# A decoder of six layers on one core: values matmuls in groups of eight heads into a whole bank

### What is the reference?

```python
def _mha(s, t, kv_w, q_w, o_w, o_b, mask):         # H = 16 heads, D = 64 wide
    k, v = jnp.split(s @ kv_w, 2, axis=-1)
    q = t @ q_w
    k, v, q = (_heads(k), _heads(v), _heads(q))
    scores = jnp.einsum('bhqd,bhkd->bhqk', q, k) * D ** (-0.5)
    scores = jnp.where(mask[:, None] == 0, jnp.float32(-1000000000.0), scores)
    attn = jax.nn.softmax(scores, axis=-1)
    o = jnp.einsum('bhqk,bhkd->bhqd', attn, v)      # the values matmuls
    return o.transpose(0, 2, 1, 3).reshape(t.shape[0], t.shape[1], H * D) @ o_w + o_b

def step(t, p):                                     # six of them, one after another
    tn = _ln(t, norm_g, norm_b)
    t = _mha(tn, tn, skv, sq, sow, sob, tgt_mask) + t       # self attention, 128 keys
    tn = _ln(t, norm_g, norm_b)
    t = _mha(src, tn, ckv, cq, cow, cob, src_mask) + t      # cross attention, 120 keys
    tn = _ln(t, pg, pb)
    return t + (jax.nn.relu(tn @ w1 + b1) @ w2 + b2), None
```

### What does the change do?

Eight heads of values matmuls write one whole bank (512 columns) and are copied out at once, where four wrote half a bank. Two rounds take the place of four in each attention, with one semaphore a round; the orders of the engines are drawn up anew around them. One of the copies that VectorE made goes, with the third round of the self attention. `take_pT` is unchanged in size, but waits for the round of eight that last read its buffer.

```diff
-                    def sa_outputs(g):
-                        need(pT_ready[g], sa_now)
-                        need(v_ready[g // 2], sa_now)
-                        need(oT_ready[(g - 1) % NG], sa_now if g else sa_now - 1)
-                        for j in range(GH):
-                            h, half = g * GH + j, j % 2
+                    def sa_outputs(i):
+                        need(pT_ready[2 * i], sa_now)
+                        need(pT_ready[2 * i + 1], sa_now)
+                        need(v_ready[i], sa_now)
+                        need(oT_ready[1 - i], sa_now if i else sa_now - 1)
+                        for j in range(2 * GH):
+                            h, half = 2 * i * GH + j, j % 2
                             last = nc.tensor.matmul(pv_b[half * D:(half + 1) * D, (j // 2) * S:(j // 2 + 1) * S],
-                                                    v[:, h * D:(h + 1) * D], pT[g % 2][:, j, :], start=True, stop=True)
-                        last.then_inc(pv_done[g], 1)
+                                                    v[:, h * D:(h + 1) * D], pT[j // GH][:, j % GH, :], start=True, stop=True)
+                        last.then_inc(pv_done[i], 1)
...
-                    def ca_outputs(g):
-                        need(cpT_ready[g], ca_now)
+                    def ca_outputs(i):
+                        need(cpT_ready[2 * i], ca_now)
+                        need(cpT_ready[2 * i + 1], ca_now)
...
-                        pairs = c_pT[g % 2][:, :, :].rearrange("k (j e) q -> k j e q", e=2)
-                        for half in range(2):
-                            last = nc.tensor.matmul(cpv_b[half * D:(half + 1) * D, 0:2 * S], ctx_vals[:, :],
-                                                    pairs[:, :, half, :], start=True, stop=True)
-                        last.then_inc(cpv_done[g], 1)
+                        for g in range(2):
+                            pairs = c_pT[g][:, :, :].rearrange("k (j e) q -> k j e q", e=2)
+                            for half in range(2):
+                                last = nc.tensor.matmul(cpv_b[half * D:(half + 1) * D, 2 * g * S:2 * (g + 1) * S], ctx_vals[:, :],
+                                                        pairs[:, :, half, :], start=True, stop=True)
+                        last.then_inc(cpv_done[i], 1)
...
                     if run_sa:
                         sa_scores(3)
-                        sa_outputs(0)
                         sa_values(1)
...
                     if run_sa:
                         sa_values(2)
-                        sa_outputs(1)
+                        sa_outputs(0)
...
                     if run_ca:
                         ca_values(0)
-                    if run_sa:
-                        sa_outputs(2)
                     if run_qkv:
                         query(1)
...
                     if run_sa:
-                        sa_outputs(3)
+                        sa_outputs(1)
+                    if run_ca:
+                        ca_values(1)
+                    if run_sa:
+                        sa_project()
                     if run_ca:
                         ca_outputs(0)
-                        ca_values(1)
-                    if run_sa:
-                        sa_project()
-                    if run_ca:
-                        ca_outputs(1)
                         ca_values(2)
                     if run_qkv:
                         key(1)
                         query(0)
                     if run_ca:
-                        ca_outputs(2)
                         ca_values(3)
                     if run_qkv:
                         value(1)
                         value(0)
                     if run_ca:
-                        ca_outputs(3)
+                        ca_outputs(1)
...
-                    need(users[(g - 2) % NG], now if g >= 2 else now - 1)
+                    need(users[(g // 2 - 1) % 2], now if g >= 2 else now - 1)
                     copy(pT[g % 2][:, :, :], bank[0:rows, :].rearrange("p (j q) -> p j q", j=GH)).then_inc(ready[g], 1)
...
-                    copy(oT[:, 2 * g:2 * g + 2, :], bank[:, 0:2 * S].rearrange("p (j q) -> p j q", j=2)).then_inc(ready[g], 1)
+                    copy(oT[:, 4 * i:4 * i + 4, :], bank[:, :].rearrange("p (j q) -> p j q", j=4)).then_inc(ready[i], 1)
```

More of the change, by code:

```diff
@@ L769, in decoder @@
         sa_mask_set, ca_mask_set, keys_set, vals_set = (sem(k) for k in ("sa_mask_set", "ca_mask_set", "keys_set", "vals_set"))
-        sc_done, masked_done, exp_done, part_done, probs_ready, pt_done, pT_ready, pv_done, oT_ready = (
+        sc_done, masked_done, exp_done, part_done, probs_ready, pt_done, pT_ready = (
             group_sems(f"sa_{k}") for k in ("scores_done", "masked_done", "exp_done", "part_done", "probs_ready",
-                                            "probs_turned", "pT_ready", "pv_done", "oT_ready"))
-        csc_done, cmasked_done, cexp_done, cpart_done, cprobs_ready, cpt_done, cpT_ready, cpv_done, coT_ready = (
+                                            "probs_turned", "pT_ready"))
+        csc_done, cmasked_done, cexp_done, cpart_done, cprobs_ready, cpt_done, cpT_ready = (
             group_sems(f"ca_{k}") for k in ("scores_done", "masked_done", "exp_done", "part_done", "probs_ready",
-                                            "probs_turned", "pT_ready", "pv_done", "oT_ready"))
+                                            "probs_turned", "pT_ready"))
         q_done, k_done, v_done, q_ready, v_ready = (
@@ L781, in decoder @@
             [sem(f"ca_{k}{i}") for i in range(2)] for k in ("q_done", "q_high_ready", "q_ready"))
+        pv_done, oT_ready, cpv_done, coT_ready = (
+            [sem(f"{k}{i}") for i in range(2)] for k in ("sa_pv_done", "sa_oT_ready", "ca_pv_done", "ca_oT_ready"))
         o_done, co_done = sem("sa_o_done"), sem("ca_o_done")
@@ L1045, in ca_values @@
                         last.then_inc(cpt_done[g], 1)
-                    def ca_outputs(g):
-                        need(cpT_ready[g], ca_now)
+                    def ca_outputs(i):
+                        need(cpT_ready[2 * i], ca_now)
+                        need(cpT_ready[2 * i + 1], ca_now)
                         need(vals_set, ca_now)
-                        if g == 0 and run_ff:
+                        if i == 0 and run_ff:
                             need(ff.tnT_ready, ff_now)
-                        need(coT_ready[(g - 1) % NG], ca_now if g else ca_now - 1)
-                        pairs = c_pT[g % 2][:, :, :].rearrange("k (j e) q -> k j e q", e=2)
-                        for half in range(2):
-                            last = nc.tensor.matmul(cpv_b[half * D:(half + 1) * D, 0:2 * S], ctx_vals[:, :],
-                                                    pairs[:, :, half, :], start=True, stop=True)
-                        last.then_inc(cpv_done[g], 1)
+                        need(coT_ready[1 - i], ca_now if i else ca_now - 1)
+                        for g in range(2):
[4 more added lines that the diff above has]
+                        last.then_inc(cpv_done[i], 1)
                     def out_projection(oT, oT_ready, wo, loaded, now, i, name, done):
@@ L1105, in body @@
                     if run_ff:
-                        turn(ff, ff_now, cpv_b, coT_ready[NG - 1])
+                        turn(ff, ff_now, cpv_b, coT_ready[1])
                     if run_sa:
@@ L1140, in body @@
                     if run_sa:
-                        sa_outputs(3)
+                        sa_outputs(1)
                     if run_ca:
-                        ca_outputs(0)
                         ca_values(1)
@@ L1147, in body @@
                     if run_ca:
-                        ca_outputs(1)
+                        ca_outputs(0)
                         ca_values(2)
@@ L1170, in take_pT, with take_oT @@
                     need(turned[g], now)
-                    need(users[(g - 2) % NG], now if g >= 2 else now - 1)
+                    need(users[(g // 2 - 1) % 2], now if g >= 2 else now - 1)
                     copy(pT[g % 2][:, :, :], bank[0:rows, :].rearrange("p (j q) -> p j q", j=GH)).then_inc(ready[g], 1)
-                def take_oT(g, now, done, bank, oT, projected, ready):
-                    need(done[g], now)
+                def take_oT(i, now, done, bank, oT, projected, ready):
+                    need(done[i], now)
                     need(projected, now - 1)
-                    copy(oT[:, 2 * g:2 * g + 2, :], bank[:, 0:2 * S].rearrange("p (j q) -> p j q", j=2)).then_inc(ready[g], 1)
+                    copy(oT[:, 4 * i:4 * i + 4, :], bank[:, :].rearrange("p (j q) -> p j q", j=4)).then_inc(ready[i], 1)
                 def take_ca_query(i):
@@ L1204, in take_value @@
                     need(v_done[i], qkv_now)
-                    need(pv_done[2 * i + 1], qkv_now - 1)
+                    need(pv_done[i], qkv_now - 1)
```

(15 more changed lines are left out.)

### What did one profiled run look like?

One profiled execution on the slowest core, in us unless ns is written; L12 is line 12 of the kernel. 1 busy time (PEld: TensorE's weight loads), 2 busy tenths in 40 slices (PEclk: granted clock), 3 DMA queues, 4 the chain that ended last, 5 costly groups with the idle time before them and its releaser, 6 DMA issues. The chain is left out here.

```text
span 2934.2 us, 77376 instructions
## 1 busy us (share of the span) xinstructions
PE 2868.0 (98%) x22096; PEld 2345.2 (80%) x22096; DVE 2021.9 (69%) x9789; ACT 2124.2 (72%) x8121; POOL 1326.2 (45%) x2155
## 2 busy tenths in 40 slices
PE   7699999999999999999999999999999999999997
PEld 5578888888888888888888888888888888888876
DVE  4476767767676777767677776767777676767764
ACT  2377777777777777777777777777777777777773
POOL 2344444444444444444444444444444444444441
PEclk9899999999999999999999999999999999999997
DMA  6400000100000010000000000010000010000000
GB/s 151 108 2 0 0 0 0 37 16 0 0 0 0 21 31 0 0 0 0 21 31 0 0 0 0 0 42 11 0 0 0 0 37 16 0 0 0 0 0 15
DMA packets 55345, 39.60 MB, mean 13 GB/s; under 512 B 20140, under 2 KB 49940, under 8 KB 55316
## 3 DMA queue, kind: packets, MB, share of 16 engines
q1 hardware_dynamic: 55236, 38.75, 4.7%
q10 hardware_dynamic: 80, 0.49, 0.1%
HBM read 31.89 MB, written 1.05 MB: 11 GB/s over the span
## 5 line engine op out<-in xcount | busy, mean ns | idle before, releaser
L1329 POOL TENSOR_TENSOR L_c_probs<-L_c_probs,L_c_part 128x480 f32<-128x480 f32 x384 | 378.9, 987 | 590.3 <-DVE L_c_part L1466 590.3
L1238 ACT ACTIVATE L_probs<-L_masked,L_least 128x128 f32<-128x128 f32 x1536 | 597.8, 390 | 58.0 <-DVE L_least L1446 49.5
L1238 ACT ACTIVATE L_c_probs<-L_c_masked,L_c_least 128x120 f32<-128x120 f32 x1536 | 583.1, 385 | 3.2 <-DVE L_c_least L1446 3.1
L1329 POOL TENSOR_TENSOR L_probs<-L_probs,L_part 128x512 f32<-128x512 f32 x384 | 399.1, 1039 | 291.7 <-DVE L_part L1466 291.7
L999 PE MATMUL bank<-L_kT,L_qT 128*128 128x256 f32 x1536 | 413.0, 391 | 3.9 <-DVE L_least L1446 3.8
L1446 DVE CUSTOM_DVE_ANT_0 L_masked<-bank,L_sa_mask_now 128x128 f32<-128x128 f32 x1536 | 352.0, 283 | 85.9 <-PE bank L999 83.5
L1446 DVE CUSTOM_DVE_ANT_0 L_c_masked<-bank,L_ca_mask_now 128x120 f32<-128x120 f32 x1536 | 337.4, 274 | 78.1 <-PE bank L1011 75.1
L1412 DVE COPY L_kT<-bank 64x512 f32<-64x512 f32 x384 | 264.5, 689 | 151.2 <-PE bank L966 145.1
L999 PEld LDWEIGHTS bank<-L_kT,L_qT 128*128 128x128 f32 x1536 | 262.1, 190 | 66.7 <-issue 39.5
L1238 ACT ACTIVATION_READ_ACCUMULATOR L_c_probs<-L_c_masked,L_c_least 128x1 f32 x1536 | 293.7, 191 | 0.0
L1238 ACT ACTIVATION_READ_ACCUMULATOR L_probs<-L_masked,L_least 128x1 f32 x1536 | 287.0, 187 | 0.0
(11 more groups left out here) (177 smaller groups left out, 6270.1 us busy)
## 6 DMA issues: line engine op xcount, KB each, us to landing
comb_q<-in_caqT SPq DMA_DIRECT2D x6, 512.0 KB, 4.9
comb_o<-in_L_xattn_ca_ow SPq DMA_DIRECT2D x6, 512.0 KB, 5.7
L_wk<-in_sa_k SPq DMA_DIRECT2D x6, 512.0 KB, 3.2
L_wq<-in_L_xattn_sa_q SPq DMA_DIRECT2D x6, 512.0 KB, 4.3
L_wv<-in_sa_v SPq DMA_DIRECT2D x6, 512.0 KB, 5.7
L_sa_wo<-in_L_xattn_sa_ow SPq DMA_DIRECT2D x6, 512.0 KB, 3.3
L_cq<-L_cq_all SPq DMA_DIRECT2D x6, 512.0 KB, 2.9
L_co<-L_co_all SPq DMA_DIRECT2D x6, 512.0 KB, 2.9
```

The costliest lines, as they stand in the source:

```text
L1238: last = nc.scalar.activation(probs[g % 2][:, j, :], masked[g % 2][:, j, :], ACT.Exp, bias=least[:, h:h + 1], scale=-1.0, accum_out=total[ ...
L1329: nc.gpsimd.tensor_tensor(probs[g % 2][:, :, :], probs[g % 2][:, :, :], bcast(part[:, g * GH:(g + 1) * GH], [S, GH, w]), ALU.mult).then_in ...
```

### How fast was the old version?

| | before |
|---|---|
| measured, median of three (lowest to highest) | 2940.33 us (2934.49 to 2940.45) |
| span of the profiled execution | 2934.2 us |
| TensorE matmuls, busy | 2868.0 us (98%) |
| TensorE weight loads, busy | 2345.2 us (80%) |
| ScalarE, busy | 2124.2 us (72%) |
| VectorE, busy | 2021.9 us (69%) |
| GpSimd, busy | 1326.2 us (45%) |
| mean granted TensorE clock | 0.990 of full speed |

### Faster or slower?

Slower: a run takes 3.2% more time than it did.

The kernel with the change takes 3031.38 us (median; 3027.49 to 3037.17), against 2940.38 us for the kernel before in the same comparison: a ratio of 1.0321, with a 95% interval of 1.0303 to 1.0339. That is 91 us more, or 0.95 us in each of the 96 steps. Between the transposes of the cross attention's z the trace shows 28.55 us per step before and 29.50 us after.

The account below looks back on a forecast made before the run. TensorE, busy 98%, bounds the kernel; 1.3 us of waits less 0.75 us saved, taken as 0.4 to 0.6 us a step, 40 to 55 us over 96 steps, lower part taken: 2975 us, between 2930 and 3005.

Parts of the forecast that it names:

- The price of a run: Values matmuls on TensorE: starting and ending a group costs about 0.25 us; seven runs per step become four, 0.75 us less.
- Four of the waits: Waits on TensorE opened by the removed groups: about 0.35, 0.4, 0.4 and 0.15 us, together 1.3 us a step.
- Query: Query projection, without the third values group ahead, waits about 0.35 us for the layer norm's output from ScalarE.
- Output projection: After the last self values only one group of transposes covers a 512-column copy of 0.597 us: a wait of about 0.4 us.
- Values projection: It waits for the key copies, 1.41 us after the keys' end, behind a now shorter queue: about 0.4 us.
- The transpose of z: The third copy of transposed probabilities now waits for all eight heads: about 0.15 us more.
- the list of waits: Waits that the removed filler groups open on TensorE: query, output projection, values projection, third copy of transposed probabilities; 1.3 us together.
- The way to the other side: ScalarE's fewer copies and VectorE's missing one let their chains run ahead; half the waits appear, 2930 us; faster had 0.14.

### Why the kernel became slower, and where the prediction was wrong

The forecast was "slower", 2975 us within 2930 to 3005; the kernel took 3031.38 us. The direction held, and so did the kind of mechanism, waits that open where filler was taken away; the size did not: 35 us were forecast, 91 came.

**The main cause.** The short groups of values matmuls were filler in TensorE's queue. Without them TensorE reaches five places before what it waits for is ready: the weight loads there show 171 us of idle time (16 us before), where merging saved three starts and ends of a run of values matmuls per step, 0.26 us each, 75 us in all. With the short groups back at their places and only the 512-column copies kept, the kernel took 2929.3 us; with ten superfluous transposes a step put into four of the gaps, 104 us of work, the changed kernel took 3031.97 us, as without them.

**The price of a run was right.** The prediction took 0.25 us for the start and end of a run of 64-wide values matmuls, from the distances of starts; the trace after shows 0.26 us, with sixteen records as with eight. The Trainium skill, in "TensorEngine Tiling (Array Packing)", section "Key Properties", says that a change of tiling mode drains TensorE, and of the tile alone does not. The trace agrees: before the change, the cross values directly behind self values followed after 0.49 us, where other work followed after 0.59 us.

**Four of the waits were named; three were sized about right, the fourth too small.** A wait is measured here as the distance beyond the transposes or scores ahead of it. To it comes the restart, which the prediction had at nothing: behind a wait the next kind of work starts later behind the waiting one (the output projection took 1.99 us to the next start in place of 1.88); behind the query this did not show. Query: 0.35 us forecast, 0.28 measured. Output projection: 0.4 forecast; 0.27 and 0.11 for the restart. Values projection: 0.4 forecast; 0.34 and 0.10 for the restart. The transpose of z, behind the third copy of transposed probabilities: 0.15 forecast; 0.24 and 0.03 for the restart.

**The step that failed: the list of waits.** The prediction listed the waits that the missing groups would open, four of them, and put everything else at nothing. It left out the down projection of the feed-forward part, which waits for a bank: VectorE reads the second half of the cross query from that bank. Before, the first values group stood ahead of the down projection, with one group of transposes and one of scores between, and the projection started 0.43 us after that read had ended (1501.64 against 1501.21 us). Without the group TensorE comes 0.84 us sooner: in the run with the down projection in a free bank it starts 7.06 us behind the start of the cross query's projection, where it was 7.90 us before (0.1 us of this is a shorter wait for the feed-forward's z, below). The read ends 7.37 us behind that same start in the changed kernel, so TensorE has to wait for it. The down projection's start went from 1.17 us behind the second transposes to 1.57, and by 0.08 us more to its successor: 0.5 us a step. With the down projection in a free bank the kernel took 2995.14 us, so 36 of the 91 us were this wait; the rest of its gap comes back as a wait for GpSimd's division. The Trainium skill, in "Perfetto Trace Analysis", section "Optimization Strategy", says of a gap that repeats on the engine that should be saturated that it "can mean there isn't enough SBUF/PSUM for the next tile to be allocated (buffer count, tile sizes)". The trace agrees for this one, 42.8 us in 94 gaps, and the run with another bank shows it. Two more gaps are waits for a bank: the values projection waits until the keys have been copied out of the bank that it writes, and the transpose of z until the third copy of transposed probabilities has been made, which itself waits for the values matmuls that read its buffer. The query and the output projection wait for data.

**The sum was then shaded the wrong way.** The forecast's own terms, 1.3 us of waits less 0.75 us saved, make 0.55 us a step, 53 us and 2993 us. The prediction rounded them to 40 to 55 us and then took 35 us, below even that; it names no term that would be smaller. Measured, waits of 1.9 us less 0.78 us saved, and 0.1 us less waiting for the feed-forward's z (below), make about 1.0, near the 0.95 us that a step took longer. The down projection's wait, 0.48 us, is more than the whole difference of 0.4 us to the forecast's terms.

**The way to the other side did not come.** It was that ScalarE's and VectorE's shorter work would halve the waits. Those engines did get 52 and 45 us less work, but what four of the waits end on, three copies and the norm's output, is released by TensorE's own matmuls a moment before (the timeline names TensorE as the releaser of each), so it could not run ahead. The fifth, VectorE's reading of the down projection's bank, came 0.1 us sooner behind the cross query's projection than before (7.37 in place of 7.47 us), and TensorE 0.84 us sooner. With the change in the self attention alone the kernel lost 1.4%, with it in the cross attention alone 0.95%.

### What carries over to other kernels?

Where a saturated engine works through a fixed queue, a short group may be worth more as filler than it costs: before merging or moving it, list for each piece of work behind it every semaphore that it needs, the release of the bank that it writes as well as the data that it reads, and compare when each comes with the new start. Merging the copies and keeping the matmuls where they stood gave the only gain here (0.34%); whether merged groups at other places in the queue would gain was not tried. A busy share says nothing of slack by itself: 98% was shown by the kernel at 2940 us and by the one at 3032 us with work that nobody needed.

### What did the runs show that was not expected?

The kernel with merged copies alone came out 10 us faster, although TensorE set its pace before and its own matmuls are unchanged. The gain sits in one place: the wait of the transpose for the feed-forward's z is 26.2 us in 92 gaps where it was 36.2 us in 94, 0.285 in place of 0.385 us each, and a step is 28.45 us in place of 28.55. The rows, of the kernel before and of the one with merged copies alone:

```profile
PEld bank L959 <- DVE L_ff_z L1435: 36.2, 94, 0.9
```

```profile
PEld bank L961 <- DVE L_ff_z L1434: 26.2, 92, 0.9
```

Ahead of it VectorE begins the statistics 0.1 us earlier behind the addition (its idle time there, 0.21 us each in 92 gaps before, is no longer listed). The run with the change in the cross attention alone still shows 19.4 us of it and the one with the self attention alone does not list it, so it goes with the self attention's copies, one of which VectorE made before. Why an addition and its successor stand closer for that was not tried.
